# Attention and item ranking: the output stored in five groups of chunks, each contiguous in memory, in place of thirteen column chunks

**Profile.** One profiled execution on the slowest core, in us unless ns is written; L12 is line 12 of the kernel. 1 busy time (PEld: TensorE's weight loads), 2 busy tenths in 40 slices (PEclk: granted clock), 3 DMA queues, 4 the chain that ended last, 5 costly groups with the idle time before them and its releaser, 6 DMA issues.

```text
span 412.0 us, 6263 instructions; the slowest of 8 cores (409.5 to 412.0 us)
## 1 busy us (share of the span) xinstructions
PE 380.9 (92%) x2020; PEld 318.9 (77%) x2020; DVE 279.4 (68%) x842; ACT 240.6 (58%) x581; POOL 88.4 (21%) x104
## 2 busy tenths in 40 slices
PE   0999999999999999999999999999999999999910
PEld 0999797997997979979979799799799993333310
DVE  1278777787787786886877868869979987222150
ACT  3377575675775766856757668667666762122240
POOL 3073120021122122211222213223423310000000
PEclk9999999999999999999999999999999999999985
DMA  7999699999733632337346364465394569999758
GB/s 181 328 339 264 191 289 327 324 297 317 254 127 121 213 124 49 115 130 215 109 138 200 127 219 129 142 199 164 100 257 164 167 196 297 328 348 347 252 138 173
DMA packets 20609, 86.48 MB, mean 210 GB/s; under 512 B 5824, under 2 KB 8032, under 8 KB 14176
## 3 DMA queue, kind: packets, MB, share of 16 engines
q1 hardware_dynamic: 17088, 81.54, 63.1%
q0 software_dynamic: 2384, 3.23, 3.1%
q10 hardware_dynamic: 1104, 1.31, 1.4%
HBM read 81.26 MB, written 4.81 MB: 209 GB/s over the span
## 4 chain that ended last, share of the span: by engine, by line
PE 84%; DMA 9%; ACT 2%; DVE 1%; issue 0%; ACTq 0%; SPq 0%
PE k_ps L650 69%; PE logit_ps L679 13%; DMA items<-items_l 7%; DMA ue_raw<-ue_l 2%; PE score_ps L662 1%; PE logit_ps L689 1%; ACT logits L474 1%; DVE x L526 1%; ACT logits L465 0%; ACTq L476 0%; ACT x_hi L375 0%; DVE logits L606 0%; ACT ue_hi L427 0%; DVE neg_max L518 0%; ACT attn L400 0%
## 5 line engine op out<-in xcount | busy, mean ns | idle before, releaser
L650 PE MATMUL k_ps<-x_hi,ue_hi 128*128 128x400 f32 x512 | 178.2, 348 | 10.5 <-ACT x_hi L375 10.5
L650 PE MATMUL k_ps<-x_lo,ue_hi 128*128 128x400 f32 x512 | 177.5, 347 | 0.0
L650 PE MATMUL k_ps<-x_hi,ue_lo 128*128 128x400 f32 x512 | 177.3, 346 | 0.0
L412 ACT ACTIVATE th<-k_ps,q_t 128x200 f32<-128x200 f32 x256 | 92.8, 422 | 63.4 <-PE k_ps L650 62.7
L650 PEld LDWEIGHTS k_ps<-x_hi,ue_hi 128*128 128x128 f32 x512 | 96.7, 189 | 18.8 <-ACT ue_hi L427 10.5
L509 DVE SCALAR_TENSOR_TENSOR weighted<-th,ve,weighted 128x400 f32<-128x400 f32 x96 | 61.8, 644 | 57.7 <-ACT weighted L421 42.6
L650 PEld LDWEIGHTS k_ps<-x_hi,ue_lo 128*128 128x128 f32 x512 | 97.4, 190 | 0.0
L650 PEld LDWEIGHTS k_ps<-x_lo,ue_hi 128*128 128x128 f32 x512 | 96.8, 189 | 0.0
L335 POOL DMA_INDIRECT mask_bias<-masked_const,where x50 | 51.1, 1022 | 186.5 <-DMA mask_bias<-masked_const,where 182.0
L679 PE MATMUL logit_ps<-items,cat 128*64 128x512 f32 (+1 forms) x416 | 87.2, 570 | 1.0 <-DMA items<-items_l 0.5
L526 DVE CUSTOM_DVE_ANT_0 x<-x,attn 128x200 f32<-128x200 f32 x256 | 81.5, 373 | 0.8 <-ACT attn L400 0.6
(11 more groups left out here) (62 smaller groups left out, 151.9 us busy)
## 6 DMA issues: line engine op xcount, KB each, us to landing
items<-items_l SPq DMA_DIRECT2D x48, 1024.0 KB, 12.5
x<-x_l SPq DMA_DIRECT2D x31, 800.0 KB, 5.5
probs_out<-logits SPq DMA_DIRECT2D x8, 256.0 KB, 8.2
mask_bias<-logits POOLq DMA_DIRECT2D x1, 1562.5 KB, 16.1
mask_now<-mask_bias POOLq DMA_DIRECT2D x12, 128.0 KB, 3.1
we_raw<-we_l SPq DMA_DIRECT2D x1, 1024.0 KB, 11.4
probs_out<-logits ACTq DMA_DIRECT2D x4, 256.0 KB, 7.4
items<-items_end SPq DMA_DIRECT2D x4, 212.0 KB, 16.6
```

The costliest lines, as they stand in the source:

```text
L412: made = nc.scalar.activation(th[:, m, cols], k_ps[:, m, cols], ACT.Tanh, bias=q_t[:, m, row:row + 1])
L650: made = nc.tensor.matmul(k_ps[:, m, 0:COLS], weights[:, k, w], moving[:, k], start=(k == 0 and n == 0), stop=(k == KT - 1 and n == 2))
```

**Timings so far.**

| what | value |
|---|---|
| time, median of three runs | 417.04 us |
| span of the profiled execution (slowest of 8 cores) | 412.0 us |
| spans of the 8 cores | 409.5 to 412.0 us |
| mean granted TensorE clock, cores 0-3 and 4-7 (medians) | 0.981 and 0.983 |
| PE busy (matmuls) | 380.9 us, 92% |
| VectorE, ScalarE busy | 279.4 us, 240.6 us |
| last matmul with items, start of its row and length | 389.47 us, 2.66 us |
| first scaled chunk starts | 395.02 us |
| stores: 8 + 1 on SyncE's queue, 4 on ScalarE's | 256 KB each, the last 53 KB |
| stores, median from issue to landing | 8.2 us and 7.4 us |

**Task.**

```python
q = last_memory @ We.T                                   # B 512, H 512
k = jnp.einsum('bsh,ih->bsi', all_memory, Ue)            # S 200
score = jnp.einsum('bsh,h->bs', jnp.tanh(q[:, None, :] + k), Ve[0])
attn = jax.nn.softmax(score, axis=1)
ctx = jnp.einsum('bs,bsh->bh', attn, all_memory)
cat = jnp.concatenate([ctx, last_memory], axis=1)
logits = cat @ item_matrix_transpose                     # 12500 items
logits = logits.at[rows, mask].set(-1000000000.0)        # 50 items of each row
return jax.nn.softmax(logits, axis=1)                    # 512 x 12500, float32
```

**Change tried.** The 13 chunks form five groups: chunk 0; 1-2; 3-5; 6-8; 9-12. In memory, each group is a block of its own, 128 lanes x the columns of the group, with no gap between lanes (2,048, 4,096, 6,144, 6,144 and 6,568 bytes a lane). VectorE scales chunks 0 to 8 and SyncE stores them in four DMAs; ScalarE scales chunks 9 to 12 and its queue stores them in one. The host puts the blocks together again. VectorE scales nine chunks before and after, ScalarE four.

```diff
-        by_act = [c for c in range(CHUNKS) if c % 3 == 2]
-        by_dve = [c for c in range(CHUNKS) if c % 3 != 2]
+        groups = [range(0, 1), range(1, 3), range(3, 6), range(6, 9), range(9, CHUNKS)]
+        by_act = groups[-1]
+        groups_dve = groups[:-1]
+        def cols_of_group(g):
+            return slice(g.start * WIDTH, min(g.stop * WIDTH, SIDE_ITEMS))
+        def piece_of(g):
+            cols = cols_of_group(g)
+            return out[P * cols.start:P * cols.stop].rearrange("(p c) -> p c", p=P)
...
-            for n, c in enumerate(by_dve):
-                sp.wait_ge(scaled_dve, n + 1)
-                sp.dma_start(out[:, cols_of(c)], logits[:, cols_of(c)]).then_inc(stored_sp, 16)
-            sp.wait_ge(stored_sp, 16 * len(by_dve))
+            for g in groups_dve:
+                sp.wait_ge(scaled_dve, g.stop)
+                sp.dma_start(piece_of(g), logits[:, cols_of_group(g)]).then_inc(stored_sp, 16)
+            sp.wait_ge(stored_sp, 16 * len(groups_dve))
...
-            for n, c in enumerate(by_act):
+            for c in by_act:
                 p = logits[:, cols_of(c)]
                 nc.scalar.activation(p, p, ACT.Copy, scale=chunk_scale[:, c:c + 1]).then_inc(scaled_act, 1)
-                act.wait_ge(scaled_act, n + 1)
-                act.dma_start(out[:, cols_of(c)], p).then_inc(stored_act, 16)
-            act.wait_ge(stored_act, 16 * len(by_act))
+            act.wait_ge(scaled_act, len(by_act))
+            act.dma_start(piece_of(by_act), logits[:, cols_of_group(by_act)]).then_inc(stored_act, 16)
+            act.wait_ge(stored_act, 16)
...
-            for c in by_dve:
+            for c in range(by_act.start):
                 p = logits[:, cols_of(c)]
                 nc.vector.tensor_scalar(p, p, chunk_scale[:, c:c + 1], None, ALU.mult).then_inc(scaled_dve, 1)
...
-    out = nc.dram_tensor("probs_out", (P, ITEMS // SIDES), F32, kind="ExternalOutput").ap()
+    out = nc.dram_tensor("probs_out", (P * (ITEMS // SIDES),), F32, kind="ExternalOutput").ap()
```

More of the change, by code:

```diff
@@ L204, in cols_of @@
             return slice(c * WIDTH, c * WIDTH + widths[c])
-        by_act = [c for c in range(CHUNKS) if c % 3 == 2]
-        by_dve = [c for c in range(CHUNKS) if c % 3 != 2]
+        groups = [range(0, 1), range(1, 3), range(3, 6), range(6, 9), range(9, CHUNKS)]
[6 more added lines that the diff above has]
+            return out[P * cols.start:P * cols.stop].rearrange("(p c) -> p c", p=P)
+        pieces = [cols_of_group(g) for g in groups]
         block = ctx.enter_context(nc.Block())
@@ L723, in _ @@
                              stop=True).then_inc(sum_crossed, 1)
+    return pieces
 def kernel(r_last_memory, r_all_memory, r_mask, L0_rec_item_matrix_transpose, L0_rec_We, L0_rec_Ue, L0_rec_Ve):
@@ L762 @@
             for name, a in maps[0].items()}
-    out = nc.dram_tensor("probs_out", (P, ITEMS // SIDES), F32, kind="ExternalOutput").ap()
-    attention_rank(nc, out=out, **args)
+    out = nc.dram_tensor("probs_out", (P * (ITEMS // SIDES),), F32, kind="ExternalOutput").ap()
+    groups = attention_rank(nc, out=out, **args)
     result = run_bass_kernel_spmd(nc, maps, core_ids=list(range(CORES)))
-    lanes = [r["probs_out"].reshape(SIDES, rows, ITEMS // SIDES) for r in result.results]
+    lanes = [np.concatenate([r["probs_out"][P * g.start:P * g.stop].reshape(SIDES, rows, g.stop - g.start)
+                             for g in groups], axis=2) for r in result.results]
     return np.concatenate([np.concatenate([l[s] for s in range(SIDES)], axis=1) for l in lanes], axis=0)
```

**After the run.** The edit saved 1.2% of the run time.

The time fell from 416.7 us (median of 4 runs, 415.98 to 417.39) to 412.06 us (median of 3 runs, 411.85 to 412.38). A fourth run of after, at 463.07 us, with which the median is 412.22 us, and a few like it of other kernels came from a slower state of the chip that any kernel can fall into, and are left out of the ratios. The ratio to the kernel before is 0.9883, 95% interval 0.9862 to 0.9904, so the kernel is 1.2% or some 4.8 us faster. A second comparison, told with the experiments, gave 0.9884 (0.9856 to 0.9913).

The account below looks back on a forecast made before the run. The prediction took the drain of the stores at the end, not scaling or issuing, to bound the kernel. It summed 417.0 - 3.7 (faster drain) + 0.4 (late start) to 413.7 us, range 412.0 to 416.9 us.

Parts of the forecast that it names:

- the rate of the item loads: End of kernel: stores in larger pieces drain at the 323 GB/s of 8 KB loads, 3.20 MB in 9.9 us.
- the drain of the stores alone sets the end: Kernel's end: DMA engines busy nine tenths or more from about 396.3 to 409.9 us, 3.20 MB at 235 GB/s.
- the terms that were called worthless (scaling, issuing): Kernel's end: scaling nine chunks takes 3.44 us, issuing nine stores 7.80 us; fewer issues save nothing, running beside the drain.
- Larger pieces are cheaper: Store drain: pieces of 2 to 6.4 KB in place of 2 KB take 9.9 us in place of 13.6 us.
- a possible limit of eight cores writing at once: Rival for the store drain: eight cores' writing holds the rate at some 230 GB/s; time near 417; no separate chance.
- that doubt: Store drain: if eight cores writing at once, not a piece's size or place, limits it, nothing is won, near 417.
- the drain's saving: Store drain at the end: 3.20 MB take 9.9 us in place of 13.6 us, 3.7 us less.
- a late start of the bulk: First two microseconds of stores: later stores wait for three and six scaled chunks, DMA runs dry, perhaps 0.4 us lost.

Follow-up runs that it names:

- A second comparison: The kernel after, unchanged, timed once more beside the kernel before, on another chip than the first four follow-up runs: 412.22 us against 417.01 us, ratio 0.9884.

**Why the time fell by more than was forecast.**

The forecast was 413.7 us, with a range of 412.0 to 416.9 us, because larger pieces would drain at the rate of the item loads. Measured were 412.1 us beside a kernel before of 416.7 us, at the lower edge of the range, and by the ratio just below it (0.9883 x 416.7 = 411.8 us). The direction, the place (the drain of the stores alone sets the end) and the terms that were called worthless (scaling, issuing) agree with the trace: all stores are issued by 400.7 us and the core ends at 410.0 us. The reason for the faster drain was wrong, and the size of the gain was too small: 3.3 us were forecast, some 4.8 us came.

**The main cause.** The time fell because pieces that start off memory's grid (the multiples of 512 bytes) are dear to write, and the change leaves far fewer of them. Before, nearly all of a core's 1,664 pieces (13 stores x 128 lanes, in rows of 25,000 bytes) started off it; after, 512 of 640 start on it. Put right alone, with the thirteen stores of 2 KB pieces kept and the rows padded from 25,000 to 25,088 bytes, the place gave a ratio of 0.9885 (0.9867 to 0.9903), as much as the whole change (0.9883, 0.9862 to 0.9904), and the drain stayed at 342 to 390 GB/s but for its first and last slices, where it had been 193 to 265 for most of its length. The number of pieces alone does nearly as much: with five stores and every group off the grid the ratio was 0.9908 (0.9890 to 0.9926) in the old rows, and 0.9899 (0.9866 to 0.9931) in groups whose lanes lay 520 bytes apart. So the change uses two levers on one cost, fewer pieces and pieces on the grid, and either alone is nearly enough. With only 8 bytes between lanes that are all off the grid the whole gain was gone, 1.0024 (1.0003 to 1.0045); as a gap of 520 bytes at the same offsets brought it back, that loss belongs to the small gap and not to the grid alone.

**"Larger pieces are cheaper" held only off the grid.** The store phase is the time from a core's first store on SyncE to its end, the mean of eight cores in one trace. Off the grid, going from thirteen to five stores in the old rows shortened it from 15.7 to 12.2 us (ratio 0.9908). On the grid, going from thirteen stores to five shortened it from 11.2 to 10.7 us, and the ratios 0.9885 and 0.9876 can't be told apart. So size helps by making fewer pieces that are off the grid. The surplus over the kernel with as many stores on the grid, times 16 DMA engines and divided by the pieces, gives nearly the same price for both, as an estimate: (15.7 - 11.2) x 16 / 1,664 = 43 ns before, (12.2 - 10.7) x 16 / 640 = 38 ns with the groups in the old rows.

**The step that failed** was to read the rate from the item loads (8 KB pieces, 323 GB/s) and put the slow drain of 235 GB/s down to the 2 KB size. In rows padded to the grid the same 2 KB pieces drained at 342 to 390 GB/s. The trace of before already held the counter-evidence: its first stores moved 2 KB pieces at 395 and 381 GB/s. The forecast saw this and took it for a possible limit of eight cores writing at once. With padded rows eight cores wrote 2 KB pieces at over 340 GB/s nearly to the end, so that limit isn't what held the drain back either. The place of a piece was named in that doubt, but had no term and no price; that the cost of it shows only after the first microseconds was missing. That the forecast still came near is partly luck: the slowest core of after moved its 3.20 MB in about 10.5 us, 305 GB/s, near the 323 of the loads, but as a mean of a stretch at about 240 and others at 341 to 436.

**The sum.** The term that was too small is the drain's saving, put at 3.7 us. It was worked out from the trace of before and taken off the median time of 417.0 us, and the two don't belong together: in the runs timed with all their cores the time is about 1.9 us above the slowest core's span (411.85 and 410.0 us, 417.06 and 415.2 us), while 417.0 is 5.0 us above the 412.0 us of that trace. So the trace was of an execution some 3 us quicker. Between the two traces the store phase went from 15.7 to 12.9 us, 2.8 us less, close to the 3.3 us forecast. In the executions timed beside the kernel after, on the same chip, the cores of before ended on average at 413.2 us and those of after at 408.8 us, 4.3 us earlier (413.18 - 408.84), and the slowest at 414.9 and 410.1 us, 4.8 us earlier. Where the slower executions of before lose their time wasn't traced. The 0.4 us set against the saving for a late start of the bulk hardly shows: in the first microsecond of data the rate is 237 to 405 GB/s where it was 260 to 395.

**What the new kernel still pays.** The last group, 6,568 bytes a lane with no gap, is off the grid, and the drain dips to about 240 GB/s for 5 us. With its lanes 6,656 bytes apart the dip is gone and the store phase is 10.7 us, not 12.6 to 12.9. Whether the time falls with it isn't settled (0.9876 against 0.9883).

**The size of the effect.** The Trainium skill, page "DMA: Bandwidth & Descriptors", section "How a descriptor splits into AXI transactions", says that a read transaction has to start on a 256-byte boundary, so that a descriptor which starts off it can take one more. By that rule 2 KB would take nine transactions in place of eight, an estimate of an eighth more time. These are writes, and they went from some 375 to some 230 GB/s, 63% more time; the direction agrees, and for the size the measurement decides. The Trainium skill, page "HBM Reference", section "Specifications (TRN2)", gives about 358 GB/s for a core while both cores of a pair stream. The trace is near it and a little above: with the padded rows the slowest core moved its 3.20 MB in about 8.9 us (395.8 to 404.7), 360 GB/s, and from 396.5 to 403.5 us it and its neighbour moved 373 and 370 GB/s.

**Open.** Only multiples of 512 bytes were tried as a grid, so whether 64 or 256 would do isn't known. Each edit changed the distance between lanes together with their place on the grid; the two layouts wholly on the grid had distances from 2,048 to 6,656 and of 25,088 bytes, and neither dipped, which speaks for the grid, but the distance wasn't varied by itself. Why the store phase of the kernel before seems about 1 us longer on one chip than on the other isn't known. Nor is it shown that there is a backlog, or whether it sits with each core or is shared by two neighbours; in the trace of before the rates of both cores of each pair fall at nearly the same time (cores 4 and 5 at about 398.5 us, with first stores at 394.11 and 396.13 us), which hints at a shared one.

**What to carry to other kernels.**

When a drain of stores sets the end, look at where each lane's piece starts in memory before making the pieces larger: a row length that is a multiple of 512 bytes, by padding, gave here all of the gain with 2 KB pieces. If rows can't be padded, use fewer and longer pieces, and leave a gap between the pieces of one store: off the grid, 8 bytes between lanes cost the whole gain and 520 bytes nearly none of it. A rate that is high at first and falls after some 2 us was here no limit of the piece size: the first slices showed nearly the rate (381 to 395 GB/s) that pieces of the same size kept almost to the end once their rows were padded (342 to 390). Before a saving from a trace is taken off a median time, compare the trace's span with the spans of the timed runs.

**What was unexpected of the hardware.**

- 2 KB pieces on a 512-byte grid were written at 342 to 390 GB/s by the slowest core while all eight wrote; the same pieces in rows of 25,000 bytes at 193 to 265 GB/s after the first slices.
- By estimates from the store phases, partly of traces of different chips, pieces off the grid cost about 40 ns of a DMA engine each while they lie apart (43 and 38 ns above; (12.0 - 10.7) x 16 / 640 = 33 ns with a gap of 520 bytes), but (16.2 - 10.7) x 16 / 640 = 138 ns with a gap of 8 bytes, and (12.6 - 10.7) x 16 / 128 = 238 ns in the last group of the kernel after, with none. Pieces at the same offsets went from a ratio of 1.0024 to 0.9899 by a gap alone.
- The cost comes late and on others: in the kernel after the dip lasts for 5 us and also slows SyncE's stores, which are on the grid and on another queue (from 405 to 406 us only they move data, at 203 GB/s). In its third microsecond of data the core still moved 436 GB/s.
